# First experts in groups of 256 tokens, with split products and weights fetched from DRAM

## The edit

Routing pads each expert's part to a multiple of 256 rows, so that there are 39 groups of 256 rows. The turned weights are written from SBUF to two DRAM tensors during the dispatch stage, 1 MB of up and 1 MB of down weights for each expert. In the tile stage SyncE fetches 256 token rows and the expert's up and down weights anew for every group, each into two buffers in turn. ScalarE makes the high parts of the tokens, the up weights and h, and the gelu; POOL makes the high parts of the down weights (a product with ones, 1024 columns at a time); VectorE makes all low parts and copies the result. Up is computed with the weights as the stationary factor, so h comes out turned and the turning of h goes. All products are split products, with 256 moving columns each: 48 for up and 48 for down in a group. The combine stage is as before.

```diff
-                pool.iota(steps32[:], [[P, TILES]], base=0, channel_multiplier=0, **exact).then_inc(s_const, 1)
+                pool.iota(steps32[:], [[granule, TILES]], base=0, channel_multiplier=0, **exact).then_inc(s_const, 1)
...
-                step.then(dve.tensor_scalar(need[:], need[:], float(P), None, ALU.mult))
+                step.then(dve.tensor_scalar(need[:], need[:], float(granule), None, ALU.mult))
...
+    GROUP = 2 * P
+    NP = (2 * BATCH * SEQ + E * (GROUP - 1)) // GROUP
...
+                    @block.scalar
+                    def _(act):
+                        for e in range(E):
+                            act.dma_start(rows_of.up[e * P:(e + 1) * P, :], upT[:, e].rearrange("p k i -> p (k i)")).then_inc(s_rows, 16)
+                        for e in range(E):
+                            act.wait_ge(down.drained, down.FILLS * (e + 1))
+                            act.dma_start(rows_of.down[e * P:(e + 1) * P, :],
+                                          downT[:, e].rearrange("p c d -> p (c d)")).then_inc(s_rows, 16)
+                        act.wait_ge(s_rows, 16 * 2 * E)
...
-                    def up(i, p):
-                        e = pe.value_load(table[0:1, bass.ds(i, 1)], min_val=0, max_val=E - 1)
-                        pe.wait_ge(s_t, i + 1)
-                        for half in range(2):
-                            wait_past(pe, s_h, 2 * i + half - 1)
-                            for k in range(KC):
-                                last = pe.matmul(up_ps[half][:], xgT[:, p, k, :], upT[:, bass.ds(e, 1), k, half * 512:(half + 1) * 512].rearrange("p a d -> p (a d)"),
-                                                 start=k == 0, stop=k == KC - 1)
-                            last.then_inc(s_upp, 1)
...
+def l0_experts_tiles(nc, sh, scratch, rows_of, table, E, NP):
+    I = 1024
+    IC = I // P
...
+    TOK = 2 * P
+    BANKS = 4
+    with ExitStack() as ctx:
+        sb, ps, sem = alloc(nc, ctx, "e0x")
+        both = lambda name, shape: [sb(f"{name}_{part}", shape, F32R) for part in ("high", "low")]
+        xg = sb("xg", [P, 2, 2, DIM])
+        xT = both("xT", [P, 2, KC, TOK])
+        up_raw = sb("up_raw", [P, 2, KC, I])
+        down_raw = sb("down_raw", [P, 2, IC, DIM])
+        up_w = both("up_w", [P, 2, KC, I])
+        down_w = both("down_w", [P, 2, IC, DIM])
+        h = sb("h", [P, BANKS, 2 * TOK])
+        hT = both("hT", [P, 2, IC, TOK])
+        y = sb("y", [P, 2, 2, DIM])
+        t_ps = ps("t_ps", [P, 512])
+        up_ps = [ps(f"up_ps{n}", [P, 512]) for n in range(BANKS)]
+        y_ps = [ps(f"y_ps{n}", [P, 512]) for n in range(2)]
...
+        tokens = scratch.tokens.rearrange("(n p) d -> p n d", p=P)
+        results = scratch.results.rearrange("(n p) d -> p n d", p=P)
+        UNROLLED = 5
+        def over_groups(engine, step):
+            for i in range(-2, 2):
+                step(i, i % 2)
+            with engine.Fori(1, (NP - UNROLLED) // 2) as pair:
+                for p in range(2):
+                    step(2 * pair + p, p)
+            for i in range(NP - UNROLLED, NP):
+                step(i, i % 2)
...
+        def there(i):
+            return not isinstance(i, int) or 0 <= i < NP
+        def loads(i, p):
+            return 16 * (i // 2 + 1) if isinstance(i, int) else 8 * (i - p) + 16
+        with nc.Block() as block:
+            @block.sync
+            def _(sp):
+                def fetch_x(i, p):
+                    sp.dma_start(xg[:, p], tokens[:, bass.ds(2 * i, 2), :]).then_inc(s_x[p], 16)
+                def expert(i):
+                    return sp.value_load(table[0:1, bass.ds(i, 1)], min_val=0, max_val=E - 1)
+                def fetch_up(i, p, after=0):
+                    e = expert(i)
+                    if not isinstance(after, int) or after:
+                        sp.wait_ge(s_ul, after)
+                    sp.dma_start(up_raw[:, p].rearrange("p k i -> p (k i)"), rows_of.up[bass.ds(e * P, P), :]).then_inc(s_u[p], 16)
+                def fetch_down(i, p, after=0):
+                    e = expert(i)
+                    if not isinstance(after, int) or after:
+                        sp.wait_ge(s_dl, after)
+                    sp.dma_start(down_raw[:, p].rearrange("p c d -> p (c d)"),
+                                 rows_of.down[bass.ds(e * P, P), :]).then_inc(s_d[p], 16)
                 for i in range(2):
+                    fetch_x(i, i)
+                    fetch_up(i, i)
+                for i in range(2):
+                    fetch_down(i, i)
+                def step(i, p):
+                    if there(i + 4):
+                        sp.wait_ge(s_tp, i + 3)
+                        fetch_x(i + 4, p)
+                        fetch_up(i + 4, p, KC * (i + 3))
+                    if there(i + 3) and there(i + 1):
+                        fetch_down(i + 3, 1 - p, KC * (i + 2))
+                    if there(i):
                         sp.wait_ge(s_y, i + 1)
+                        sp.dma_start(results[:, bass.ds(2 * i, 2), :], y[:, p]).then_inc(s_st[p], 16)
+                over_groups(sp, step)
+                for n in range(2):
+                    sp.wait_ge(s_st[n], 16 * ((NP + 1 - n) // 2))
+            @block.tensor
+            def _(pe):
+                def turn(i, p):
+                    pe.wait_ge(s_x[p], loads(i, p))
+                    wait_past(pe, s_t, i)
+                    for k in range(KC):
+                        for t in range(2):
+                            last = pe.transpose(t_ps[:, k * TOK + t * P:k * TOK + (t + 1) * P], xg[:, p, t, k * P:(k + 1) * P],
+                                                sh.ident[:])
+                    last.then_inc(s_tp, 1)
+                def up(i, p):
+                    pe.wait_ge(s_t, i + 1)
+                    pe.wait_ge(s_ul, KC * (i + 1))
+                    for n in range(BANKS):
+                        wait_past(pe, s_h, BANKS * (i - 1) + n + 1)
+                        for c in range(2):
+                            at = slice((2 * n + c) * P, (2 * n + c + 1) * P)
+                            last = split_product(pe, up_ps[n][:, c * TOK:(c + 1) * TOK],
+                                                 [([w[:, p, k, at] for w in up_w], [a[:, p, k, :] for a in xT]) for k in range(KC)])
+                        last.then_inc(s_upp, 1)
+                def down(i, p):
+                    pe.wait_ge(s_hl, BANKS * (i + 1))
+                    pe.wait_ge(s_dl, KC * (i + 1))
+                    wait_past(pe, s_y, i - 1)
+                    for t in range(2):
+                        last = split_product(pe, y_ps[p][:, t * DIM:(t + 1) * DIM],
+                                             [([a[:, p, c, t * P:(t + 1) * P] for a in hT], [w[:, p, c, :] for w in down_w])
+                                              for c in range(IC)])
+                    last.then_inc(s_yp, 1)
+                def step(i, p):
+                    if there(i + 2):
+                        turn(i + 2, p)
+                    if there(i + 1):
+                        up(i + 1, 1 - p)
+                    if there(i):
                         down(i, p)
+                over_groups(pe, step)
+            @block.scalar
+            def _(act):
+                def front(i, p):
+                    act.wait_ge(s_tp, i + 1)
+                    act.copy(xT[0][:, p].rearrange("p k s -> p (k s)"), t_ps[:]).then_inc(s_xh, 1)
+                    act.wait_ge(s_u[p], loads(i, p))
+                    for k in range(KC):
+                        act.copy(up_w[0][:, p, k, :], up_raw[:, p, k, :]).then_inc(s_uh, 1)
+                def gelu(i, p):
+                    for n in range(BANKS):
+                        act.wait_ge(s_upp, BANKS * i + n + 1)
+                        wait_past(act, s_hl, BANKS * (i - 1) + n + 1)
+                        act.activation(h[:, n, :], up_ps[n][:], ACT.Gelu).then_inc(s_h, 1)
+                        act.wait_ge(s_h, BANKS * i + n + 1)
+                        act.copy(hT[0][:, p, 2 * n:2 * n + 2, :].rearrange("p c s -> p (c s)"), h[:, n, :]).then_inc(s_hh, 1)
+                def step(i, p):
+                    if there(i + 2):
+                        front(i + 2, p)
+                    if there(i + 1):
+                        gelu(i + 1, 1 - p)
+                over_groups(act, step)
+            @block.gpsimd
+            def _(pool):
+                def down_high(i, p):
+                    pool.wait_ge(s_d[p], loads(i, p))
+                    wait_past(pool, s_yp, i - 1)
+                    for k in range(KC):
+                        half = slice(k * IC // 2, (k + 1) * IC // 2)
+                        pool.tensor_tensor(down_w[0][:, p, half, :], down_raw[:, p, half, :], sh.ones[:, 0:1].unsqueeze(2).broadcast_to([P, IC // 2, DIM]), ALU.mult).then_inc(s_dh, 1)
+                def step(i, p):
+                    if there(i + 1):
+                        down_high(i + 1, 1 - p)
+                over_groups(pool, step)
```

(125 more changed lines are left out.)

## What the kernel has to compute

```python
# t: normalised tokens (4096, 256); w_up (8, 1024, 256); w_down (8, 256, 1024)
best = top_k(t @ gate_w.T + expert_bias, 2)
for each token and each of its 2 experts e:
    h = gelu(t @ w_up[e].T)          # 1024
    y = h @ w_down[e].T              # 256
out = sum over its experts of weight * y
```

## Baseline

| what | value |
|---|---|
| time, median of 3 (lowest, highest) | 3484.83 us (3484.28, 3486.73) |
| the profiled execution's own time | 3511.71 us |
| its span, mean granted clock | 3510.0 us, 0.888 |
| busy: PE, DVE, ACT, POOL | 80%, 53%, 34%, 21% |
| layer 0 experts, first up product to last one's start | 1127.8 to 1699.7 us |
| L2723 up matmuls | 264.6 us, x576 |
| L2741 down matmuls | 260.5 us, x1152 |
| L2732 turns of h | 74.9 us, x576 |
| L2769 gelu on ACT | 86.1 us, x144 |
| L2782 copy of turned h on DVE | 92.8 us, x144 |

### Profiler output for the unedited kernel

The page is one execution under the profiler, slowest core; times in us unless marked ns, Lnnn a source line. Parts: engine busy times, 40 slices in busy tenths (PEclk is TensorE's granted clock), DMA queues, the critical chain, the costliest instruction groups (busy, mean ns, idle before and its releaser), DMA issues. The chain is left out here.

```text
span 3510.0 us, 57335 instructions
## 1 busy us (share of the span) xinstructions
PE 2799.3 (80%) x18151; PEld 2188.7 (62%) x18152; DVE 1855.9 (53%) x4215; ACT 1190.3 (34%) x3060; POOL 742.7 (21%) x665
## 2 busy tenths in 40 slices
PE   3877699999753999999408999999996888964497
PEld 3766578888642777777306777777775856643263
DVE  4555389888442222222256666666666567735223
ACT  1330133333320111111235545554553467640121
POOL 0000144445124000000332333333333001100303
PEclk9998699999865999999759999999998989975695
DMA  7000000000133111111230000000000733333463
GB/s 278 0 0 2 0 1 1 0 0 0 49 121 123 33 33 33 33 33 33 61 98 1 1 1 0 0 0 0 0 0 30 235 95 86 89 98 107 135 180 117
DMA packets 165356, 184.99 MB, mean 53 GB/s; under 512 B 22208, under 2 KB 152464, under 8 KB 163728
## 3 DMA queue, kind: packets, MB, share of 16 engines
q1 hardware_dynamic: 136464, 144.86, 13.4%
q0 software_dynamic: 9216, 25.18, 2.2%
q10 hardware_dynamic: 19584, 13.79, 1.2%
HBM read 115.57 MB, written 68.19 MB: 52 GB/s over the span
## 5 line engine op out<-in xcount | busy, mean ns | idle before, releaser
L1580 POOL TENSOR_TENSOR a_prob<-a_prob,a_rden 128x1024 f32<-128x1024 f32 x128 | 242.4, 1894 | 603.6 <-DVE a_rden L1610 603.6
L1531 ACT ACTIVATE a_prob<-a_s_ps,a_ntop 128x256 f32<-128x256 f32 x512 | 236.8, 475 | 353.2 <-DVE a_ntop L1605 353.2
L2723 PE MATMUL e0x_up_ps<-e0w_upT,e0x_xgT 128*128 x576 | 264.6, 603 | 0.8 <-ACT e0x_xgT L2766 0.6
L2789 DVE COPY e0x_y<-e0x_y_ps 128x256 f32<-128x256 f32 x72 | 30.6, 425 | 438.8 <-PE e0x_y_ps L2741 438.8
L2741 PE MATMUL e0x_y_ps<-e0w_downT,e0x_hT 128*128 x1152 | 260.5, 379 | 1.0 <-DVE e0x_hT L2782 1.0
L2741 PEld LDWEIGHTS e0x_y_ps<-e0w_downT,e0x_hT 128*128 128x128 f32 x1152 | 218.8, 190 | 61.3 <-issue 35.2
L2826 POOL DMA_INDIRECT e0c_ya<-sorted_results,e_slots x64 | 62.5, 977 | 622.9 <-PEq L2817 596.1
L2197 DVE TENSOR_REDUCE x1a_top<-x1a_s_ps 128x4 f32<-128x1024 f32 x128 | 156.0, 1222 | 71.1 <-PE x1a_s_ps L2058 69.4
L2143 ACT ACTIVATE x1a_prob<-x1a_st_ps,x1a_mask_now 128x512 f32<-128x512 f32 x256 | 162.7, 688 | 88.5 <-PE x1a_st_ps L2074 86.4
L1605 DVE TENSOR_REDUCE a_ntop<-a_s_ps 128x4 f32<-128x1024 f32 x128 | 156.4, 1222 | 65.5 <-PE a_s_ps L1456 65.5
L2723 PEld LDWEIGHTS e0x_up_ps<-e0w_upT,e0x_xgT 128*128 128x128 f32 x576 | 104.6, 191 | 106.9 <-issue 106.4
(11 more groups left out here) (554 smaller groups left out, 7692.4 us busy)
## 6 DMA issues: line engine op xcount, KB each, us to landing
x_qk<-head_rows SPq DMA_DIRECT2D x384, 64.0 KB
head_rows<-x1p_rows_out SPq DMA_DIRECT2D x32, 512.0 KB, 4.1
e1w_ew<-in_L_ffn_expert_w_dram SPq DMA_DIRECT2D x8, 2048.0 KB, 17.9
sorted_tokens<-zeros SPq DMA_DIRECT2D x12, 1024.0 KB, 21.5
e1x_xg<-sorted_tokens SPq DMA_DIRECT2D x96, 128.0 KB, 2.3
sorted_results<-e1x_y ACTq DMA_DIRECT2D x96, 128.0 KB, 2.4
e0x_xg<-sorted_tokens SPq DMA_DIRECT2D x72, 128.0 KB, 2.0
sorted_results<-e0x_y SPq DMA_DIRECT2D x72, 128.0 KB, 1.7
```

Of the source, the lines that this page charges most:

```text
L1531: last = act.activation(prob[:, h % RING, n, t, :], s_ps[:, n, t * SEQ:(t + 1) * SEQ], ACT.Exp, bias=ntop[:, h % RING, n, t:t + 1], accum_ ...
L1580: last = pool.tensor_tensor(p, p, scale_of, ALU.mult)
L2723: last = pe.matmul(up_ps[half][:], xgT[:, p, k, :], upT[:, bass.ds(e, 1), k, half * 512:(half + 1) * 512].rearrange("p a d -> p (a d)"), s ...
```

## A guess before measuring

TensorE was taken to bound the tile stage, with VectorE just below it. 3484.8 - 109 (tile stage) + 8 (collisions) + 15 (dispatch writes) = 3399 us; predicted 3400 us, between 3368 and 3448.

## Timing with the edit

New time over old: 0.9738, so faster.

The changed kernel takes 3392.66 us (median of 4 runs, 3390.53 to 3393.7) beside 3484.56 us before (4 runs): ratio 0.9738, 95% interval 0.9721 to 0.9755, 91.9 us less.

What follows compares the result with a forecast made beforehand.

Steps and rivals of the forecast that it cites:

- Forecast for the tile stage: First experts' tile stage: TensorE needs 11.8 us a group, 460 us for 39; 472 with filling and draining, 109 less than before.
- 12 of filling: Tile stage: filling the pipeline with 1 MB fetches and their splitting, and draining it, costs some 12 us.
- the allowance of 0.2 us a group for collisions with POOL: Tile stage: 0.2 us a group allowed for collisions, 8 us more in all.
- the turns of tokens: Tile stage, TensorE: four turns a group, about 0.3 us on top of 96 products at 0.12 us.
- Forecast for the dispatch stage: Dispatch stage: writing 16.8 MB, 42 to 48 us of transfer at DMA share 0.3, adds perhaps 15 us.
- The wait for the last write: Dispatch stage: the last write and some crowding together add perhaps 15 us.
- VectorE and POOL: Tile stage: VectorE's 9.0 us plus 3.8 standing beside POOL, less 1 to 2, is about 11.5 a group, just below TensorE.
- The forecast of the slower outcome: Tile stage: VectorE's blocked time not hidden, TensorE's clock around 0.75, 15.4 us a group, kernel 3531 us; chance of slower 0.04.
- The fetching of weights: Tile stage: the 2.6 MB a group fit, some 7 us of full transfer at 278 GB/s and DMA share 0.7 to 0.8.

Runs made afterwards that it cites:

- second trace of before: The kernel before, unchanged, traced once more: traced span 3482.5 us, timed runs 3486.56 us (8 runs), ratio 1.0004.

## Afterwards

### Why the prediction was right

The change makes layer 0's experts run in 39 groups of 256 tokens instead of 72 tiles of 128, with three fp32r products of high and low parts (split products) for each float32 one, and the weights are written to DRAM once and fetched for every group. The prediction said 3400 us, and 3392.66 was measured, 91.9 us less than before.

**The main cause: TensorE's products got cheaper, and TensorE sets the time before and after.** From 1200 to 1500 us it is busy 100 us in 100 at granted clock 1.00 in both kernels. Two tiles took 16.0 us before (result copies 7.93 and 8.11 us apart in turn); a group takes 11.96. With all of the new structure and work kept but direct float32 products in place of the split ones, the kernel took 3481.4 us instead of 3392.7. A direct product with 256 columns takes 0.432 us, three split ones take 0.36, and there are 32 in a group: 32 x 0.072 = 2.3 us, times 39 is 90 us, and 88.7 were measured. The Trainium skill, page "FP8 and Floating Point Precision", section "TensorE Precision Notes", counts true float32 as four passes through the array, high and low parts in all four pairings; the split product leaves out the low by low pairing. The traces agree as far as they go: a direct product costs as much as 3.6 fp32r products of the same size, more than three and less than four; the passes themselves aren't seen.

TensorE in one tile before, from the timeline:

```profile
1399.46 0.38 PE L2714 MATMUL e0x_t_ps<-ident,e0x_xg 128*128 128x128 f32 x2
1399.68 1.04 PE L2732 MATMUL e0x_h_ps<-ident,e0x_h 128*128 128x128 f32 x8
1400.55 3.63 PE L2723 MATMUL e0x_up_ps<-e0w_upT,e0x_xgT 128*128 x8
1404.02 3.62 PE L2741 MATMUL e0x_y_ps<-e0w_downT,e0x_hT 128*128 x16
1407.47 0.38 PE L2714 MATMUL e0x_t_ps<-ident,e0x_xg 128*128 128x128 f32 x2
```

**What the structure alone gains it also spends.** Up and down took 3.47 + 3.45 us a tile, 13.8 for two tiles, the same as 32 direct products in the new structure. Turning h cost 0.87 us a tile (1399.68 to 1400.55), 63 us for 72 tiles, and it is gone. But 39 groups hold 9984 rows where 72 tiles held 9216: three more groups of 14.25 us (the pace with direct products) are 43 us. Filling and draining the pipeline take 5 us more, so the stage with direct products is 565.0 us against 582.0, 17 less, and the dispatch stage takes back 13. So the same kernel with direct products is only 4 us faster than before (3481.4 against 3485.4). The 63 and the 43 are worked out from the traces; no run took them apart.

**The sum, term by term.** Forecast for the tile stage: 460 us for 39 groups at 11.8, plus 12 of filling, plus 8 for collisions, 480 in all; it took 476.3. The term that was mis-sized was the allowance of 0.2 us a group for collisions with POOL: there were none, and TensorE never waited between 1200 and 1500 us. Against that, the turns of tokens cost 0.44 us a group instead of 0.3, so the pace is 11.96 and not 11.8 (6 us more for the stage), and filling and draining cost 9.9 us (476.3 - 39 x 11.96). That the total came within 8 us is in part luck, since these misses have opposite signs.

Forecast for the dispatch stage: 15 us more for 16.8 MB of writes, a guess from a DMA share of only 0.3; 13.1 were found. The size was right and the picture of it was not. That share is a mean over slices of 88 us; in the dispatch stage of the second trace of before, without the writes, it was 0.65 from 1020 to 1060 us and 0.43 after. The wait for the last write, which the forecast counted, costs hardly anything (10.9 us from the last scatter to the first turn of tokens, 10.3 before). The cost is that the writes delay the loads of the down weights: a load lands after 7.1 us instead of 4.7, VectorE gets the turned weights late and normalises the next tokens late, and POOL's scatters, which otherwise start every 1.27 us, pause for 7.7 and 5.5 us. Writing the rows a second time added another 27.1 us (3419.8 us), more than twice the price of the first: the DMA share in the later part of the stage was 0.43 before, 0.80 after and 0.93 with the second copy, so the first copy had largely used up the idle DMA time.

**VectorE and POOL.** The prediction said that VectorE stands when it reads two SBUF operands while POOL works, and that this would stay hidden. Both are so. The two operations that make the low parts of the up weights took 4.00 us beside POOL and 2.36 us when the high parts of the down weights were made on ScalarE instead of POOL, while the kernel's time stayed at 3393.1 us. VectorE's operations with one PSUM operand kept 0.69 us beside POOL, and 2.1 of POOL's 3.75 us fell on those and on VectorE's waits, where the forecast had 1 to 2. So VectorE came through a group in 10.7 us and not 11.5, and stood 1.3 us waiting for TensorE. With POOL's work doubled that margin was gone: VectorE was busy or standing for 95 to 97 us in 100, TensorE waited for the low parts of h, and the kernel took 3471.5 us, a group 13.9 us. The Trainium skill, page "SBUF — State Buffer", section "SBUF: two separate sides", says of the pair of ports to SBUF that both engines use that it is locked and not shared, "whichever [...] starts first gets the pair for the whole instruction; the other fully blocks". The two stretched operations agree within 0.14 us: they end at 1307.33 us, and POOL's end at 1305.12 plus their own 2.35 is 1307.47. With POOL doubled, POOL's own 7.5 us and VectorE's 7.2 of two-operand work add up to 14.7 us and a group took 13.9, so on this measurement the blocking was 0.8 us a group short of complete; why is open.

**The forecast of the slower outcome** (TensorE with gaps, its clock down at 0.75, 15.4 us a group) didn't come about. Even with POOL doubled, when TensorE was busy for 90 us in 100, its granted clock was 0.95 to 0.98.

**The fetching of weights** was free in the tile stage, as forecast: 222 GB/s at a DMA share of 0.61, with the 1 MB fetches landing after about 5 us. ScalarE waited for up weights twice, 3.3 us in all, and POOL once for down weights, 20 us, while the pipeline filled.

### What to carry to other kernels

Where TensorE is busy all the time at full clock, count the interval between its products in a phase that already uses the form you want, multiply, and add the turns; this gave 11.8 us a group where 11.96 was measured. Then add up each helper engine for one step, with POOL's time added to VectorE's two-operand work, and see that the sum stays below TensorE's: here VectorE had 1.3 us to spare, so POOL's work cost nothing, and doubling it cost 79 us. In a stage with little TensorE work, look at the single waits and not at the mean DMA share: here the writes cost 13 us by making a few loads late. Take a second trace of the kernel before, if its traced execution isn't near the timed median, before you assign microseconds to stages.

### What was not expected of the hardware

- The traced execution of before took 3511.7 us where 3484.6 is usual, at nearly the same clock (0.888 and 0.891) and with the same tile stage. The dispatch stage, in which indirect scatters and loads of weights share the DMA engines, was 101.7 us in one trace and 90.6 in the other. The difference is two pauses between POOL's scatters, 5.6 and 7.7 us from start to start instead of 1.27, in which VectorE's next tokens came late; the second trace has none. TensorE waited 45.7 us for loads of down weights in the stage of the first trace and 16.6 in that of the second. Why the loads came late in that execution was not found out.
- In the dispatch stage of the changed kernel the DMA engines reached 414 GB/s at a share of 1.02 between 1040 and 1060 us.
- Splitting into high and low parts saves a sixth and not more: three fp32r products of 256 columns took 0.36 us, one direct float32 product 0.43.
- Work with two SBUF operands isn't the only work of VectorE that stands beside POOL. In the first cross attention of the kernel before, a copy of 8 columns from SBUF to SBUF that started at 870.20 us, just after POOL, took 1.67 us; the next of the same form took 0.16 us at 874.70, after POOL was through.
